# First attention of a gated cross-attention block: four heads instead of two in each step of the software pipeline

### Which function is being tuned?

```python
def _L0_xattn_ref(Q, K, V, W_q, W_k, W_v, W_o):      # Q = layernorm(x), K = V = ctx
    q = (Q @ W_q).reshape(B, Sq, 16, 64).transpose(0, 2, 1, 3)
    k = K @ W_k
    v = V @ W_v
    scores = jnp.einsum('bhqd,bkd->bhqk', q, k) / jnp.sqrt(64.0)
    scores = jnp.where(causal[None, None], scores, NEG_INF)
    attn = jax.nn.softmax(scores, axis=-1)
    out = jnp.einsum('bhqk,bkd->bhqd', attn, v)
    return out.transpose(0, 2, 1, 3).reshape(B, Sq, 1024) @ W_o
x = x + jnp.tanh(g_xattn[0]) * _L0_xattn_ref(_layernorm(x), ctx, ctx, ...)
```

### Which lines change?

A step now handles four heads (two pairs) and a batch has four steps. Scores of the four heads lie in three banks with an order of their own, in which a 128-column product of one head stands beside a 256-column product of the other; the query of both pairs fills one bank, which is also that of the preparation; values of both pairs fill one bank. Scores and the query's copy are no longer double-buffered from step to step. ScalarE and VectorE evict query and output of both pairs in one instruction of 512 columns. The order of the steps changes on all engines: on TensorE it is scores, a piece of preparation, transposes of the first pair, projection of the quad before, transposes of the second pair, query, values. VectorE's step has the row maximum of the next quad between the evictions. The maxima, exponentials, scalings and transposes of each head are the same operations as before.

```diff
         oH, oL = (sb(n, [P, 2, SEQ], F32R, p1) for n in ("oH", "oL"))
-        q_bank, s_bank, pT_bank, o_bank, wo_bank, prep_bank = (
-            bank[0], bank[1:3], bank[3:5], bank[5], bank[6], bank[7])
-        NPAIR = NB * PAIRS
+        prep_bank, s_bank, pT_bank, o_bank, wo_bank = bank[0], bank[1:4], bank[4:6], bank[6], bank[7]
+        QB = PAIRS // 2
+        NQ = NB * QB
+        s_at = {(0, 0): (s_bank[0][:, 0:P], s_bank[0][:, P:BLK]),
+                (0, 1): (s_bank[1][:, 0:P], s_bank[2][:, 0:SEQ]),
+                (1, 0): (s_bank[0][:, BLK:512], s_bank[2][:, SEQ:512]),
+                (1, 1): (s_bank[1][:, BLK:512], s_bank[1][:, P:BLK])}
...
-            for r in range(-5, 1):
+            for r in range(-2, 1):
                 step(0, r)
             with eng.Fori(0, NB // 2 - 1) as it:
-                for r in range(1, 2 * PAIRS + 1):
+                for r in range(1, 2 * QB + 1):
                     step(it * 2, r)
-            for r in range(1, 2 * PAIRS + 1):
+            for r in range(1, 2 * QB + 1):
                 step(NB - 2, r)
...
                 def q(b0, p):
-                    act.wait_ge(q_mm, nth(b0 * PAIRS + p + 1))
-                    act.wait_ge(s_mm, nth(b0 * PAIRS + p - 1))
-                    act.activation(q_sb[:, p % 2, :], q_bank[:, 0:SEQ], ACT.Copy, scale=DK ** -0.5).then_inc(q_done, 1)
-
-                def exp(b0, p, h):
-                    g = (b0 * PAIRS + p) * 2 + h
-                    r = (2 * p + h) % 8
+                    u = b0 * QB + p
+                    act.wait_ge(q_mm, nth(u + 1))
+                    act.wait_ge(s_mm, nth(u))
+                    act.activation(q_sb[:, :, :], prep_bank[:, :].rearrange("p (a n) -> p a n", a=2), ACT.Copy,
+                                   scale=DK ** -0.5).then_inc(q_done, 1)
...
                 def o(b0, p):
-                    act.wait_ge(pv_mm, nth(b0 * PAIRS + p + 1))
-                    act.activation(oH[:, p % 2, :], o_bank[:, 0:SEQ], ACT.Copy).then_inc(o_high, 1)
+                    act.wait_ge(pv_mm, nth(b0 * QB + p + 1))
+                    act.activation(oH[:, :, :], o_bank[:, :].rearrange("p (a n) -> p a n", a=2), ACT.Copy).then_inc(o_high, 1)
 
                 def step(b0, r):
                     nb, npar, ok = ahead(b0, r, 1)
+                    if there(b0, r - 1):
+                        o(b0, r - 1)
+                    if ok and r % QB == 0:
+                        cT(nb)
+                    if ok and r % QB == 1:
+                        xT(nb, npar)
+                    if ok and r % QB == 2:
+                        kv(nb, npar)
+                    if ok and r % QB == 3:
+                        v(nb, npar)
                     if there(b0, r):
-                        o(b0, r)
-                    if ok and r % PAIRS == 1:
-                        cT(nb)
-                    if ok and r % PAIRS == 2:
-                        xT(nb, npar)
-                    if ok and r % PAIRS == 3:
-                        kv(nb, npar)
-                    if ok and r % PAIRS == 4:
-                        v(nb, npar)
-                    if there(b0, r + 3):
-                        exp(b0, r + 3, 0)
-                        exp(b0, r + 3, 1)
-                    if there(b0, r + 5):
-                        q(b0, r + 5)
+                        pT(b0, r, 0)
+                    if there(b0, r + 1):
+                        exp(b0, r + 1, 0, 0)
+                        exp(b0, r + 1, 0, 1)
+                    if there(b0, r):
+                        pT(b0, r, 1)
+                    if there(b0, r + 1):
+                        exp(b0, r + 1, 1, 0)
                     if there(b0, r + 2):
-                        pT(b0, r + 2)
-                    if isinstance(b0, int) and b0 * PAIRS + r == -5:
+                        q(b0, r + 2)
+                    if there(b0, r + 1):
...
-                def rowmax(b0, p, h):
-                    r = (2 * p + h) % 8
-                    u = b0 * PAIRS + p
+                def rowmax(b0, p, pr):
+                    u = b0 * QB + p
                     dve.wait_ge(s_mm, nth(u + 1))
-                    dve.wait_ge(pT_mm, nth((u - 4) * 2 + h + 1))
-                    dve.sem_inc(dve_goes, 1)
-
-                    dve.tensor_tensor_reduce(probs[:, r, 0:P], s_bank[h][:, 0:P], mask[:, P:2 * P], -1.0, -MASKED * 10,
-                                             ALU.add, ALU.min, negmax[:, r, 0:1])
-                    dve.tensor_tensor_reduce(probs[:, r, P:BLK], s_bank[h][:, P:BLK], mask[:, :], -1.0, -MASKED * 10,
-                                             ALU.add, ALU.min, negmax[:, r, 1:2]).then_inc(max_done, 1)
...
                 def o(b0, p):
-                    low(o_high, b0 * PAIRS + p + 1, oL[:, p % 2, :], o_bank[:, 0:SEQ], oH[:, p % 2, :], o_low)
+                    low(o_high, b0 * QB + p + 1, oL[:, :, :], o_bank[:, :].rearrange("p (a n) -> p a n", a=2), oH[:, :, :], o_low)
...
                 def step(b0, r):
                     nb, npar, ok = ahead(b0, r, 1)
                     second, spar, some = ahead(b0, r, 2)
-                    b = b0 + r // PAIRS
+                    b = b0 + r // QB
                     if there(b0, r):
-                        o(b0, r)
-                    if ok and r % PAIRS == 1:
+                        inverse(b0, r, 1)
+                    if there(b0, r - 1):
+                        o(b0, r - 1)
+                    if there(b0, r + 1):
+                        rowmax(b0, r + 1, 0)
+                    if there(b0, r):
+                        pT(b0, r, 0)
+                    if ok and r % QB == 0:
                         cT(nb)
-                    if ok and r % PAIRS == 2:
+                    if ok and r % QB == 1:
                         xT(nb, npar)
-                    if r % PAIRS == 0 and (not isinstance(b, int) or b >= 1):
+                    if there(b0, r + 1):
+                        rowmax(b0, r + 1, 1)
+                    if there(b0, r):
+                        pT(b0, r, 1)
+                    if there(b0, r + 1):
+                        inverse(b0, r + 1, 0)
...
                 def q(b0, p):
-                    u = b0 * PAIRS + p
+                    u = b0 * QB + p
                     b, par, j = batch_of(b0, p)
                     if j == 0:
                         pe.wait_ge(xT_low, nth(b + 1))
                     pe.wait_ge(q_done, nth(u))
-                    cols = slice(j * P, (j + 1) * P)
-                    n = 0
-                    for k in range(KD):
-                        for w, c in ((WqH, xTH), (WqL, xTH), (WqH, xTL)):
-                            i = pe.matmul(q_bank[:, 0:SEQ], w[:, k, cols], c[:, par, k, :], start=(n == 0), stop=(n == 3 * KD - 1))
-                            n += 1
+                    if isinstance(b0, int) and u == 0:
+                        pe.wait_ge(v_done, nth(1))
+                    nb, _, ok = ahead(b0, p - 2, 1)
+                    if ok:
+                        pe.wait_ge((cT_low, xT_low, kv_done, v_done)[(p - 2) % QB], nth(nb + 1))
+                    for pr in range(2):
+                        cols = slice((2 * j + pr) * P, (2 * j + pr + 1) * P)
+                        n = 0
+                        for k in range(KD):
+                            for w, c in ((WqH, xTH), (WqL, xTH), (WqH, xTL)):
+                                i = pe.matmul(prep_bank[:, pr * SEQ:(pr + 1) * SEQ], w[:, k, cols], c[:, par, k, :],
+                                              start=(n == 0), stop=(n == 3 * KD - 1))
+                                n += 1
                     i.then_inc(q_mm, 1)
 
                 def scores(b0, p):
-                    u = b0 * PAIRS + p
+                    u = b0 * QB + p
                     b, par, j = batch_of(b0, p)
                     if j == 0:
                         pe.wait_ge(kv_done, nth(b + 1))
                     pe.wait_ge(q_done, nth(u + 1))
-                    pe.wait_ge(max_done, nth(2 * u))
-
-                    for t in range(TB):
-                        for h in range(2):
+                    pe.wait_ge(max_done, nth(4 * u))
+
+                    for even, odd in (((0, 0), (0, 1)), ((0, 1), (0, 0)), ((1, 0), (1, 1)), ((1, 1), (1, 0))):
+                        for h, (pr, t) in enumerate((even, odd)):
                             rows = slice(h * DK, h * DK + DK)
-                            i = pe.matmul(s_bank[h][:, t * P:t * P + (t + 1) * P], q_sb[rows, p % 2, t * P:(t + 1) * P],
+                            if (pr, t, h) == (1, 1, 0):
+                                pe.wait_ge(s_odd, nth(u + 1))
+                            i = pe.matmul(s_at[(pr, h)][t], q_sb[rows, pr, t * P:(t + 1) * P],
                                           k_sb[rows, par, 0:(t + 1) * P], start=True, stop=True)
+                            if (pr, t, h) == (0, 1, 1):
+                                i.then_inc(s_odd, 1)
                     i.then_inc(s_mm, 1)
 
-                def pT(b0, p, h):
```

(138 more changed lines are left out.)

43 lines of the change are left out of this document (19 added, 24 removed).

### What does the profiler show before the change?

The page is one execution under the profiler, slowest core; times in us unless marked ns, Lnnn a source line. Parts: engine busy times, 40 slices in busy tenths (PEclk is TensorE's granted clock), DMA queues, the critical chain, the costliest instruction groups (busy, mean ns, idle before and its releaser), DMA issues. The chain is left out here.

```text
span 1014.0 us, 24629 instructions
## 1 busy us (share of the span) xinstructions
PE 919.4 (91%) x7058; PEld 709.4 (70%) x7074; DVE 640.9 (63%) x2286; ACT 691.6 (68%) x2008; POOL 522.2 (51%) x992
## 2 busy tenths in 40 slices
PE   4999999999999999999999699988999966777775
PEld 3777787778777877787777455548999964444443
DVE  3566656665666566656656555536666674889994
ACT  4777777777777777777777555555555533899996
POOL 3455345534553455345534412454444572788885
PEclk9999999999999999999999799998999986999999
DMA  8100000000000000040000000001100000000001
GB/s 211 45 23 2 21 21 21 0 21 21 21 0 21 21 21 0 21 140 4 0 1 1 22 1 0 1 1 42 32 22 29 21 1 1 12 31 21 31 31 43
DMA packets 26539, 24.78 MB, mean 24 GB/s; under 512 B 5248, under 2 KB 25856, under 8 KB 26496
## 3 DMA queue, kind: packets, MB, share of 16 engines
q1 hardware_dynamic: 26208, 24.26, 8.0%
q10 hardware_dynamic: 288, 0.00, 0.0%
HBM read 20.06 MB, written 4.19 MB: 24 GB/s over the span
## 5 line engine op out<-in xcount | busy, mean ns | idle before, releaser
L375 POOL TENSOR_SCALAR probs<-probs,rowinv 128x128 f32<-128x128 f32 x256 | 95.2, 372 | 277.9 <-DVE rowinv L535 277.7
L666 PE MATMUL bank<-ident,probs 128*128 128x128 f32 x768 | 127.0, 275 | 2.8 <-POOL probs L376 2.8
L447 ACT ACTIVATE probs<-probs,negmax 128x256 f32<-128x256 f32 x256 | 127.0, 496 | 0.0
L376 POOL TENSOR_SCALAR probs<-probs,rowinv 128x256 f32<-128x256 f32 x256 | 122.4, 478 | 0.0
L656 PE MATMUL bank<-k_sb,q_sb 64*128 64x128 f32 (+1 forms) x1024 | 119.5, 352 | 0.5 <-DVE negmax L529 0.4
L527 DVE CUSTOM_DVE_ANT_0 probs<-bank,mask 128x128 f32<-128x128 f32 x256 | 73.9, 289 | 65.2 <-PE bank L656 58.6
L679 PE MATMUL bank<-probsT,v_sb 128*64 128x256 f32 (+1 forms) x1024 | 111.5, 338 | 1.3 <-DVE oL L510 1.3
L445 ACT ACTIVATE probs<-probs,negmax 128x128 f32<-128x128 f32 x256 | 100.6, 393 | 12.8 <-DVE negmax L529 12.4
L529 DVE CUSTOM_DVE_ANT_0 probs<-bank,mask 128x256 f32<-128x256 f32 x256 | 107.5, 420 | 0.2 <-issue 0.2
L679 PEld LDWEIGHTS bank<-probsT,v_sb 128*64 128x64 f32 x1024 | 62.3, 136 | 61.7 <-issue 35.7
L456 ACT ACTIVATE oH<-bank 128x256 fp32r<-128x256 f32 x128 | 49.2, 384 | 75.7 <-PE bank L679 74.2
(11 more groups left out here) (230 smaller groups left out, 2611.0 us busy)
## 6 DMA issues: line engine op xcount, KB each, us to landing
x_all<-in_x_dram SPq DMA_DIRECT2D x16, 256.0 KB, 2.8
ctx_sb<-in_ctx_dram SPq DMA_DIRECT2D x16, 256.0 KB, 3.0
ctx<-in_ctx_dram SPq DMA_DIRECT2D x16, 256.0 KB, 2.7
out_dram<-x_all SPq DMA_DIRECT2D x16, 256.0 KB, 2.1
raw<-in_L_xattn_W_q_dram SPq DMA_DIRECT2D x1, 1024.0 KB, 8.3
raw<-in_L_xattn_W_o_dram SPq DMA_DIRECT2D x1, 1024.0 KB, 11.5
raw<-in_L_ffn_w_gate_dram SPq DMA_DIRECT2D x1, 1024.0 KB, 7.0
raw<-in_L_ffn_w_up_dram SPq DMA_DIRECT2D x1, 1024.0 KB, 9.7
```

Of the source, the lines that this page charges most:

```text
L375: pool.tensor_scalar(probs[:, r, 0:P], probs[:, r, 0:P], rowinv[:, r, 0:1], 1.0, ALU.mult, ALU.mult)
L376: pool.tensor_scalar(probs[:, r, P:BLK], probs[:, r, P:BLK], rowinv[:, r, 1:2], 1.0, ALU.mult, ALU.mult).then_inc(norm_done, 1)
L447: act.activation(probs[:, r, P:BLK], probs[:, r, P:BLK], ACT.Exp, bias=negmax[:, r, 1:2], scale=-1.0, accum_out=rowsum[:, r, 1:2]).then_in ...
L666: i = pe.transpose(pT_bank[h][:, n * P:(n + 1) * P], probs[:, r, c:c + P], ident[:, :])
```

### What were the times without the change?

| | |
|---|---|
| median of 3 runs | 1018.15 us (1014.24 to 1018.35) |
| profiled execution, its own time | 1015.82 us |
| span of the trace | 1014.0 us |
| TensorE matmul busy | 919.4 us (91%) |
| TensorE weight load busy | 709.4 us (70%) |
| ScalarE busy | 691.6 us (68%) |
| VectorE busy | 640.9 us (63%) |
| GpSimd busy | 522.2 us (51%) |

### What did the forecast say?

TensorE was taken to set the pace in the first attention; 0.37 and 0.2 us, together 0.57 us in 64 quads, give 36 us, less 4 us for filling and draining, so 986 us, range 966 to 1010.

### Faster or slower?

Change in run time: -3.3%.

The kernel took 983.58 us (median of 4 runs, 981.34 to 984.59) against 1017.42 us before in the same session: a ratio of 0.967 with a 95% interval of 0.9641 to 0.9698, so 34 us or 3.3% faster. The profiled execution took 982.83 us with a span of 981.0 us.

A forecast was written before the change was run, and what follows sets the result against it.

The forecast's parts named there:

- The first term: First attention on TensorE: six handovers between groups in a quad where two pairs had twelve, 0.37 us less a quad.
- The second term: Scores in the first attention: a 128-column product beside a 256-column one lets one more pass overlap, 0.2 us a quad.
- merged evictions: Output and query evictions in the first attention: merging saves ScalarE and VectorE time, but they are off the path.
- The feared case: Single buffers make TensorE wait each step, 0.7 us in 64 quads, 45 us: about 1031 us; slower by over 0.5%: 0.09.
- Filling and draining: Ends of the first attention's pipeline: with coarser steps it fills and drains later, 4 us given back.

### Why was the prediction right, and where its reasons were not?

**The time.** 986 us was forecast in a range of 966 to 1010; 983.58 us was measured, 0.967 of before. The forecast took two gains for each four heads, 0.37 us for handovers between groups of products and 0.2 us for a better overlap in the scores, 36 us together, and gave 4 us back for a pipeline with coarser steps. That TensorE sets the pace in the first attention held: in the steady stretch its waits for other engines cost nothing before and 0.1 us in every second batch after, and the same products run in less time. That the total came so near is in part luck: the first gain was larger than forecast, the second does not exist, and unchanged later stages took 4 to 5 us more in the profiled execution.

**The main cause.** TensorE works in three shapes here: the full array (transposes, query, projection), two halves of 64 rows (scores, and the transposes of v in the preparation) and two halves of 64 columns (values). The main cause of the gain is that TensorE changes shape less often: before, every pair of heads had three such changes; now every four heads have three. Each change leaves some 0.1 us at the end of the group that stops, and up to 0.1 us more at the start of the next, whose first weight load starts together with its product (301.608 and 301.610 us in the scores before) and not 0.1 us ahead of it, as inside the group. The single starts show the price: passes of scores that lie 0.11 and 0.22 us apart inside a group take 0.21 us as the first and 0.31 us as the last. Within the changed kernel itself the same scores take 1.51 us ahead of full-array work and 1.42 us ahead of the transposes of v, which have their shape. Altogether four heads went from 7.86 to 7.27 us without preparation.

The batches of four kernels agree on a price. The counts of changes are from the code, the times are means of the distances between the transposes of ctx from 60 to 500 us:

| kernel | changes of shape a batch | us a batch |
|---|---|---|
| before | 26 | 33.75 |
| changed | 12 | 31.11 |
| changed, with the values of the two pairs issued apart | 20 | 32.68 |
| before, with the query moved between scores and values | 34 | 35.54 |

The change saves 2.65 us for 14 changes, the values apart cost 1.57 us for 8 and the moved query 1.78 us for 8: 0.19, 0.20 and 0.22 us for each. In 16 batches the change saves 42 us so; filling and draining take some 5 us of it back, and the later stages, 4 to 5 us slower, are spoken of below.

The Trainium skill, "TensorEngine Tiling (Array Packing)", section "Key Properties", says that a change of the tiling mode, unlike a change of tile, drains TensorE. By that rule the number of changes counts and not that of groups, and the traces agree: with the query moved between scores and values, the kernel before had five groups a pair instead of six but four changes instead of three, and took 1044.04 us, 2.8% more. With the values of the two pairs issued apart, two more changes in four heads, the changed kernel went from 983.58 to 1004.56 us.

**The first term, handovers, 0.37 us for four heads.** A handover is the extra time between the last product of one group and the first of the next. Right in kind, too small. Nearly all of the 0.59 us measured is handovers: values 0.17, scores 0.19, transposes 0.12, projection 0.10, query 0.01 us less. (Over whole batches with their preparation it is 0.66 us for four heads.) The prediction counted twelve handovers against six as if each were alike. Of the six in a pair, three change the shape; the others cost up to 0.09 us (the first query product after transposes has its successor 0.20 instead of 0.12 us later) or nothing. Three transposes took 0.24 us ahead of the query and 0.42 us ahead of scores, and the prediction read a handover of up to 0.18 us from that; some 0.08 us of them come back in the first query product, so the change of shape itself costs about 0.1 us there.

**The second term, unlike widths, 0.2 us for four heads.** This step failed. It supposed that two heads overlap only as neighbours and that a 128-column product beside one of 256 would overlap more. The starts of the two heads lie 6 to 7 ns apart, and 128 columns of both take the 0.11 us of one full-array transpose of 128 columns, so they ran fully side by side before. Put into the kernel before alone, the order left scores at 0.86 us a pair and brought 0.2% (ratio 0.9982, 0.997 to 0.9995). The size came true by accident: scores did lose 0.19 us, through one entry and one exit less. And the two terms together, 0.57 us, came near the measured 0.59 only because the first was too small by about what the second claimed. An estimate that fits a duration (0.85 us) is not proof of the mechanism that was fitted to it.

**What the order is for.** It makes the use of three banks nearly free; with like widths three banks hold the same scores, but cost time. Both heads write the third bank, head 1 first and head 0 last, with a semaphore between. In the order of the change, head 1's product comes early and the wait is over when it is reached. With like widths the signal comes one product later, head 0's next weights load too late, and scores take 1.63 instead of 1.51 us (991.0 us in all, ratio 0.9761). With the order kept and only the signal given one product later they take 1.62 us, and the second stage starts 6 us later, though that kernel's total, 985.24 us, can't be told from the changed one's. The Trainium skill, "TensorEngine Tiling (Array Packing)", section "Gotcha 1: PSUM Pressure", says that different row tiles can't access the same PSUM bank at once and that software has to keep them apart; it fits the wait in the code, and no run here took the wait away.

**The merged evictions and the risk of single buffers.** The prediction held the merged evictions to be off the path. With them cut in halves again the time was 985.01 us and a batch took 31.08 us instead of 31.06. The feared case, TensorE waiting 0.7 us in each step for the output's subtraction, did not come: TensorE's only idle time in the table of waits from 200 to 480 us is issue.

**Filling and draining, 4 us.** The right sign, and about the size: 16 batches would bring 42 us, and at the start of the second stage the changed kernel is 37.6 us ahead, so some 5 us are lost at the ends. Up to the first projection it takes 2.5 us more, and from the last scores product to the second stage 18.4 instead of 14.4 us, with waits of up to 2.3 us for VectorE.

**What stays open.** At the end it is 33 to 34 us ahead. The later stages, unchanged, took 446.2 us in the profiled execution before and 450.8 us in that after. In the other kernels tried, the same stages took 444.3 us (unlike widths in the kernel before), 445.7 (later signal), 446.6 (values apart), 449.9 (query moved in the kernel before), 451.0 (like widths) and 453.2 us (evictions halved), with no order by old or new structure, so that these 4 us can't be put down to the change. Where the variation comes from was not settled; the changed kernel's later stages had a mean granted clock of 0.95 and 0.93 where those before had 0.95 and 0.94.

### What carries over to other kernels?

When TensorE is busy all the time and waits for no other engine, measure the distances between the starts of neighbouring groups: a group that costs more ahead of one neighbour than ahead of another shows a handover that can be saved. Look also at what the next group's first product then takes, since part of the difference can come back there. Count changes of the array's shape, not groups, and put work of one shape together, more heads a step if the banks allow. Where two halves of the array share a bank, order the products so that the signal between them is given well before it is needed.

### What was not expected of the hardware?

- Two heads on separate row halves ran with starts 6 to 7 ns apart, in both passes of each product; the order of their widths made no difference (0.86 us a pair either way).
- Changes of shape are dear beside the work: two more in each four heads, with not one product added, cost 1.57 us a batch (32.68 against 31.11 us).
- A signal given one product later delayed the scores of one head by 0.11 us. Where full-array work followed, that work started 0.11 us later; where a product on the other head's 64 rows followed, it started no later (1.42 us after the start of the scores in both kernels).
